# Layer 0 of a factorization tower in three fp32r passes over split products, with fields moved between ScalarE and VectorE

**Profile.** One profiled execution on the slowest core, in us unless ns is written; L12 is line 12 of the kernel. 1 busy time (PEld: TensorE's weight loads), 2 busy tenths in 40 slices (PEclk: granted clock), 3 DMA queues, 4 the chain that ended last, 5 costly groups with the idle time before them and its releaser, 6 DMA issues.

```text
span 741.4 us, 10564 instructions
## 1 busy us (share of the span) xinstructions
PE 689.8 (93%) x2901; PEld 495.6 (67%) x2901; DVE 557.6 (75%) x1933; ACT 348.7 (47%) x1048; POOL 437.3 (59%) x416
## 2 busy tenths in 40 slices
PE   0609999999999999999999999999999999999998
PEld 0503767676767777767777877777777777778473
DVE  2302789898989898979896398989898989999300
ACT  0600537364646455555554155565555554556202
POOL 6777467574777887767778168544444453545400
PEclk9955999999999999999999999999999999999899
DMA  9101231121230303021212102103212113000000
GB/s 333 8 8 28 69 85 54 46 60 42 62 94 13 93 12 89 17 77 28 75 33 71 33 3 76 28 9 92 64 37 62 41 56 118 1 1 1 0 1 0
DMA packets 27717, 37.42 MB, mean 50 GB/s; under 512 B 9959, under 2 KB 13223, under 8 KB 27402
## 3 DMA queue, kind: packets, MB, share of 16 engines
q1 hardware_dynamic: 22234, 30.29, 14.1%
q0 software_dynamic: 4992, 1.29, 2.2%
q10 hardware_dynamic: 432, 5.18, 1.8%
HBM read 8.77 MB, written 0.00 MB: 12 GB/s over the span
## 4 chain that ended last, share of the span: by engine, by line
PE 80%; DVE 11%; POOL 5%; issue 3%; DMA 1%; ACT 0%; DVEq 0%; POOLq 0%; ACTq 0%
PE y_ps L346 18%; PE y_ps L348 16%; PE y_ps L347 16%; PE acc L330 14%; DVE prod L537 8%; POOL emb L259 5%; PE z_ps L362 5%; PE g_ps L355 4%; PE y_ps L428 2%; PE turn_x L313 2%; DVE x_tail L511 2%; PE y_ps L383 2%; DVE z L515 1%; PE turn_x L320 1%; DMA emb<-in_tbl,idx 1%
## 5 line engine op out<-in xcount | busy, mean ns | idle before, releaser
L537 DVE SCALAR_TENSOR_TENSOR prod<-y_ps,x_p,prod 128x128 f32<-128x128 f32 x1600 | 436.5, 341 | 64.4 <-PE y_ps L348 62.0
L635 ACT ACTIVATE prod<-y_ps,x_p 128x128 f32<-128x128 f32 x768 | 219.6, 369 | 280.3 <-PE y_ps L348 279.1
L346 PE MATMUL y_ps<-w_head,x_head 128*128 128x512 f32 (+1 forms) x640 | 307.2, 480 | 5.3 <-DVE prod L537 4.6
L269 POOL TENSOR_TENSOR prod<-prod 128x896 f32<-128x896 f32 x64 | 135.5, 2118 | 200.8 <-DVE prod L537 200.4
L348 PE MATMUL y_ps<-w_head,x_tail 128*128 128x512 f32 (+1 forms) x640 | 249.4, 390 | 0.0
L347 PE MATMUL y_ps<-w_tail,x_head 128*128 128x512 f32 (+1 forms) x640 | 248.7, 389 | 0.0
L259 POOL DMA_INDIRECT emb<-in_tbl,idx x156 | 156.3, 1002 | 44.6 <-issue 35.0
L346 PEld LDWEIGHTS y_ps<-w_head,x_head 128*128 128x128 f32 x640 | 120.2, 188 | 61.4 <-issue 19.3
L347 PEld LDWEIGHTS y_ps<-w_tail,x_head 128*128 128x128 f32 x640 | 120.7, 189 | 45.5 <-issue 23.3
L348 PEld LDWEIGHTS y_ps<-w_head,x_tail 128*128 128x128 f32 x640 | 120.3, 188 | 26.3
L330 PE MATMUL acc<-z_ring,w_tiles 117*128 117x512 f32 (+1 forms) x224 | 117.5, 609 | 0.0
(11 more groups left out here) (55 smaller groups left out, 287.0 us busy)
## 6 DMA issues: line engine op xcount, KB each, us to landing
rep<-x_sb SPq DMA_DIRECT2D x350, 78.0 KB
g_sum<-in_L_rec_W ACTq DMA_DIRECT2D x2, 2496.0 KB, 11.4
emb<-in_tbl,idx POOLq DMA_INDIRECT x156, 2.4
rep<-in_W_top SPq DMA_DIRECT2D x1, 768.0 KB, 4.7
z_ring<-in_L_rec_W SPq DMA_DIRECT2D x1, 760.5 KB, 12.4
rep<-in_W_top SPq DMA_DIRECT2D x1, 512.0 KB, 4.5
bias_top<-in_b_top SPq DMA_DIRECT2D x6, 0.5 KB
idx<-in_ids SPq DMA_DIRECT2D x1, 78.0 KB, 2.4
```

The source lines that it names most:

```text
L269: nc.gpsimd.tensor_tensor(buf[:, 0:7], buf[:, 0:7], buf[:, 7:14], ALU.add).then_inc(pool_done, 1)
L346: pe.matmul(dst, head, wh, start=True, stop=False)
L537: nc.vector.scalar_tensor_tensor(lane, src, x0_scalar(t, j), lane, ALU.mult, ALU.add).then_inc(dve_done, 1)
L635: nc.scalar.activation(prod[:, t % 2, i], y_ps[(t * BANKS + k) % SLOTS][:, m * H:(m + 1) * H], ACT.Copy, scale=x0_scalar(t, j)).then_inc(a ...
```

**Timings so far.**

| | before |
|---|---|
| time, median of 3 | 742.92 us |
| the profiled execution's own time | 743.24 us |
| its span in the profile | 741.4 us |
| TensorE (PE) busy | 689.8 us, 93% |
| VectorE (DVE) busy | 557.6 us, 75% |
| ScalarE (ACT) busy | 348.7 us, 47% |
| GpSimd (POOL) busy | 437.3 us, 59% |
| chain that ended last, PE's share | 80% |
| layer 0 products of VectorE (L505) | 107 of one group, 683 ns mean |
| field products of VectorE (L537) | 1600, 436.5 us busy |
| field products of ScalarE (L635) | 768, 219.6 us busy |

**Task.**

```python
def _cin_layer(X0, Xi, W, b):                     # W: 128 x (39 * Fi)
    Wr = W.reshape(H, F0_, Fi)
    return jnp.einsum('hjk,bjd,bkd->bhd', Wr, X0, Xi) + b[None, :, None]

X0 = Xi = e                                       # B=512, F0=39, D=16
for W, b in [(W0, b0), (W1, b1), (W2, b2)]:       # Fi = 39, 128, 128; H = 128
    Xi = _cin_layer(X0, Xi, W, b)
    res.append(Xi.sum(axis=2))
z = jnp.concatenate(res, axis=1)
h = jnp.concatenate([z, dense_ctx], axis=1)
h = jnp.maximum(h @ W_top1 + b_top1, 0.0)
h = jnp.maximum(h @ W_top2 + b_top2, 0.0)
y = h @ W_top3
```

**Change tried.** Layer 0 now works as layer 1 does. ScalarE copies each product tensor `z_ring` to an fp32r head (`z_heads`), VectorE subtracts it to give an fp32r tail (`z_tails`), and TensorE takes three fp32r passes with split weights `w0_head` and `w0_tail`. ScalarE takes four banks of a tile (16 fields) and VectorE six (23 fields); GpSimd adds 18 lanes where it added 14. Layer 2 is done by quarters of the batch, three quarters of it between the tiles, six products after a bank, which makes `g_sum` half as large; the staging areas of the weights move. The banks at which the work of layer 0 stands are new.

```diff
-ACT_BANKS = (2, 5, 8)
+ACT_BANKS = (1, 3, 6, 8)
-Z_RING = 6
+Z_RING = 3
+H_RING = 4
-EMB_AT, X0P_AT = 2, 6
+EMB_AT, X0P_AT = 1, 6
-DVE_L0 = (15, 16, 17, 18, 25, 26, 27)
-PE_L0 = (18, 19, 21, 22, 28, 29, 30)
-ACT_X1, DVE_X1T, DVE_Z0 = 32, 34, 36
+DVE_Z = (7, 7, 8, 17, 17, 27, 27)
+ACT_ZH = (8, 8, 11, 18, 18, 28, 28)
+DVE_ZT = (9, 9, 16, 19, 19, 29, 29)
+PE_L0 = (12, 13, 19, 22, 23, 32, 33)
+ACT_X1, DVE_X1T, DVE_Z0 = 36, 37, 38
-BLK_OPS = {2: 2, 5: 1, 8: 1}
-L2_FIRST, L2_PER_BANK = (HALF_T + 1) * BANKS + 8, 5
+BLK_OPS = {1: 1, 3: 1, 6: 1, 8: 1}
+L2_FIRST, L2_PER_BANK = 1, 6
...
-        g_sum = sb("g_sum", [P, NG, HALF_B])
+        g_sum = sb("g_sum", [P, NG, P])
...
-                nc.gpsimd.tensor_tensor(buf[:, 0:7], buf[:, 0:7], buf[:, 7:14], ALU.add).then_inc(pool_done, 1)
...
+                while n > 2:
+                    half = n // 2
+                    nc.gpsimd.tensor_tensor(buf[:, 0:half], buf[:, 0:half], buf[:, n - half:n], ALU.add).then_inc(pool_done, 1)
+                    n, done = n - half, done + 1
+                    pool.wait_ge(pool_done, done)
...
-                pe.wait_ge(z_ready, n + 1)
+                pe.wait_ge(zh_made, n + 1)
+                pe.wait_ge(zt_made, n + 1)
...
-                mm = pe.matmul(acc0[:], w0_tiles[0:r, t], z_ring[0:r, n % Z_RING], start=t == 0, stop=t == NT0 - 1)
+                head, tail = z_head[0:r, n % H_RING], z_tail[0:r, n % H_RING]
+                pe.matmul(acc0[:], w0_head[0:r, t], head, start=t == 0, stop=False)
+                pe.matmul(acc0[:], w0_head[0:r, t], tail, start=False, stop=False)
+                mm = pe.matmul(acc0[:], w0_tail[0:r, t], head, start=False, stop=t == NT0 - 1)
...
-                    mm = pe.matmul(z2_ps[:, half * HALF_B:(half + 1) * HALF_B], w2_tiles[:, j], g_sum[:, j, :],
+                    mm = pe.matmul(z2_ps[:, c * P:(c + 1) * P], w2_tiles[:, j], g_sum[:, j, :],
...
-                    first = (t * BANKS + k - L2_FIRST) * L2_PER_BANK
-                    if 0 <= first < NF:
-                        l2_products(0, range(first, min(first + L2_PER_BANK, NF)))
+                    first = (k - L2_FIRST) * L2_PER_BANK
+                    if t >= TPC and t % TPC == G_LAG and 0 <= first < NF:
+                        l2_products(t // TPC - 1, range(first, min(first + L2_PER_BANK, NF)))
...
+            def z_tails(s, t):
+                n = NT0 * s + t
+
+                dve.wait_ge(zh_made, n + 1)
+                r = l0_rows(t)
+                nc.vector.tensor_tensor(z_tail[0:r, n % H_RING], z_ring[0:r, n % Z_RING],
+                                        z_head[0:r, n % H_RING].bitcast(F32), ALU.subtract).then_inc(zt_made, 1)
...
+            def z_heads(s, t):
+                n = NT0 * s + t
+                act.wait_ge(z_ready, n + 1)
...
+                r = l0_rows(t)
+                nc.scalar.activation(z_head[0:r, n % H_RING], z_ring[0:r, n % Z_RING], ACT.Copy).then_inc(zh_made, 1)
```

**After the run.** Slower: a run takes 6.1% more time than it did.

The kernel became slower: 787.16 us, the median of 4 runs (783.45 to 793.86), against 742.98 us before (740.39 to 743.23, 4 runs); the ratio is 1.0611, with a 95% interval of 1.0571 to 1.0651. The profiled execution took 785.81 us. In one of the experiments two of the four executions came out over 1.5% longer than its fastest, at a lower granted clock, and the time given there is that of the other two.

The account below looks back on a forecast made before the run. TensorE was taken to bound the kernel, busy 89.1 to 89.4 of every 90 us. The terms were 743 - 19 + 9 + 3 + 1 = 737 us, range 727 to 752.

Parts of the forecast that it names:

- 19 us saved on TensorE: Layer 0 products on TensorE: three fp32r passes in place of one fp32 product save 0.17 us each, 112 times, 19 us.
- 13 us given back in small waits: Sum of the losses forecast: 9 us waiting for x1, 3 us from GpSimd, 1 us in the first step.
- Layer 2 by quarters at no cost: Layer 2 on TensorE: half the columns, twice the products, zero in total if weight loads keep pace; 8 us moves from tail to tiles.
- VectorE keeps its load of 34 us a step and so can follow: VectorE per step: 16 fields lost and seven tails gained, both about 4.5 us, so 34 us stays, in a 36.2 us step.
- A tail was priced at 0.67 us: Layer 0 tails on VectorE: seven per step at 0.67 us each, about 4.5 us.
- The wait for x1, about 9 us: x1's tail moves from bank 34 to 37 of 40; TensorE waits 0.5 to 0.8 us per step, about 9 us.
- GpSimd in tiles 10 to 37, about 3 us: GpSimd's addition chain grows from 4.7 to about 6.1 us; with three gathers, 9.9 us per tile against 9.1, costing about 3 us.
- The first step, about 1 us: First step: the longer chain to the tails gives back about 1 us of the saving, as products are shorter at low clock.
- The way named as the strongest to be slower: VectorE, 94% full, cannot smooth bursts: each step waits 2 us, GpSimd costs 10 us, ending at 765 us; slower overall had 0.27.

**Why the prediction was wrong.**

The prediction was 737 us, with 19 us saved on TensorE and 13 us given back in small waits. Measured were 787.16 us against 742.98.

**The main cause.** The seven subtractions a step that make the fp32r tails of layer 0 stand in bursts on VectorE, six of them right behind the last bank of a tile, and hold up both the layer 0 sums and the release of PSUM banks; a part of that comes only because GpSimd's additions, made longer by the change, begin at the same moment. The runs make a table of two by two (us, medians):

| | with tails | without tails |
|---|---|---|
| GpSimd's whole chain, 18 lanes | 787.2 | 748.2 |
| only its last addition | 760.5 | 741.1 |

Without the tails alone the kernel is 39.0 us faster, with the short chain alone 26.6, with both 46.1. So the tails cost 19.4 us by themselves (760.5 less 741.1), the chain costs 7.1 by itself (748.2 less 741.1), and 19.6 us arise only where both are there. The clock is in these numbers too: among the tiles it was at 1.2 GHz for 27 us with both, 7 and 10 us with one of them, and not at all with neither, whose last part then ran at the lower clock for 17 us. From the first bank to the last alone the profiled executions give 20.9, 7.3 and 22.7 us in place of 19.4, 7.1 and 19.6.

**19 us saved on TensorE: right.** An fp32 product was put at 0.87 us and three fp32r passes at 0.69; the trace has 0.69, and the time of TensorE's own instructions between the first and the last bank fell by 16 us for layer 0 (105 of the 112 products lie there).

**Layer 2 by quarters at no cost: right in the sum.** A record of 128 columns takes 0.115 us for 0.22. The end became 11.3 us shorter and the tiles got 9 us more of it.

**VectorE keeps its load of 34 us a step and so can follow: this step failed.** Its size was too small: the sixteen fields fewer took 4.0 us a step off VectorE, but the tails put on 5.7, where both were put at 4.5. More than that, the load was taken as a mean. In the tiles VectorE is busy 69 to 81 of 90 us, no more than before, and has 95 us in all in which it waits for TensorE; but TensorE can only be four banks ahead, about 2.8 us, and a burst of two products of pairs, one bank and two tails is longer than that, about 3.4 us (1.3, 0.85 and 1.3, an estimate from their rows). With GpSimd's chain nearly gone, so that no tail was above 0.95 us, TensorE still lost 20.9 us at the four banks of a step whose layer 0 sums come right after a burst (12, 13, 32 and 33 of forty); without tails it lost 2.7 at banks 12 and 13 and under 1 at the other two. Moving the sums to later banks didn't help but took the kernel to 821 us: TensorE then waited for a free bank, 52 us in all. A term was missing too: the products of pairs moved forward to bank 7, where in the first step their operands had not landed, and TensorE waited 3.9 us for the first tail.

**A tail was priced at 0.67 us: wrong for one in twelve.** The price came from products of pairs that stood where GpSimd had nothing to add. The median tail took 0.68 us, but nine of 112 took 1.4 to 3.4, each while GpSimd's additions ran. In the Trainium skill, "SBUF — State Buffer", section "Who interferes with whom", a VectorE instruction with two SBUF inputs contends with a GpSimd instruction that reads SBUF; its section "SBUF: two separate sides" has the one that starts first hold the shared ports for its whole length and the other fully blocked. The trace agrees where the tail began behind the addition: a second tail took 3.15 us when it met an addition of nine lanes of 2.7 us, and 1.50 us when that addition was cut into three of 1.0 us. It goes against it where the tail began 0.2 us ahead: one such tail took 3.4 us beside the addition of nine lanes, and two took 3.7 us beside the three additions of 1.0 us, one after another.

**The wait for x1, about 9 us: right.** What TensorE took at the last bank of the steps beyond its own instructions is 13.6 us, while the same at their first bank fell from 7.1 to 1.2, so it adds 7.7 us net. The reason was only half right: the wait stays at 13.6 us when VectorE is relieved of the tails, which leaves the later place of the hand-over; no run moved that alone.

**GpSimd in tiles 10 to 37, about 3 us: too small.** Its chain of additions was put at 6.1 us; it took 5.9 without the tails and 6.6 with them, as the tails hold it up in turn. That a tile with three gathers outgrows a tile of TensorE was right. What was missed is that the lag ends in one wait, 7.04 us for the last gathers of the third quarter of the batch, and that the clock of TensorE falls with it: 6.8 us at 1.2 GHz from 345.2 us on. On the kernel before, the new split of fields with its longer chain, alone, took 748.0 us for 743.0, with a wait of 6.3 us for the same gathers and 10.2 us at the lower clock. "TensorE: Matmul & The Clock Gate" of the Trainium skill, section "What's actually happening", has the array at 1.2 GHz when it has been idle and at 2.4 GHz when it has been busy. The trace agrees behind the wait of 7.04 us; it also shows 3.4 us at 1.2 GHz behind a wait of only 1.44 us. How much of the 44 us the six stretches (27 us) are was not measured apart. TensorE was busy for 22 us of them, and there a pass of 512 columns started 0.42 us after the last and not 0.23, which makes about 10 us (an estimate).

**The first step, about 1 us: right in size.** The first bank started 1.8 us later than before.

**The way named as the strongest to be slower** had this mechanism, VectorE's bursts and late banks, and 765 us for it. It had the right place and half the size, 22 us over before where 44 were measured; it did not count that tails and additions meet (19.6 us).

**What to carry to other kernels.**

When work is moved to an engine with spare time, count its longest burst against the lead that the buffers give (here four banks, 2.8 us), and not its mean load. Here 4.0 us of short products less and seven tails of 0.68 us more in a step cost 19 us even with GpSimd nearly out of the way. Look also at what the new instruction will run beside: a VectorE operation on two SBUF tensors right behind the instruction that releases GpSimd is at the worst place, and its price has to be read from rows where the two meet. An instruction that seems to come too early on TensorE may be filling a wait; moving it later took the waits around it from 28 to 52 us here.

**What was not expected of the hardware.**

A VectorE subtraction of 0.68 us took up to 3.4 us beside a GpSimd addition of 2.7 us, and about 1.5 us beside one of 1.0, but 3.7 us where it began 0.2 us ahead of three of them; GpSimd's addition in turn had 21 of 64 cases over 1.25 times its median of 2.70 us, up to 3.61, and none without the tails. TensorE's granted clock fell to 1.2 GHz for 3.4 us behind waits of 1 to 2 us (at 285.6, for one), but not behind every one: waits of 1.45 and 1.41 us at 461.0 and 698.7 us left it at 2.4 GHz. The kernel before, whose longest named wait among the tiles was 1.3 us, kept 2.4 GHz there throughout. And with the same instructions at the end, the last 138 of TensorE took 38.4 us at the full clock and 46.1 us at 0.81 of it.
